# Earlier sums of |w1| and |w2|, V's rows between W_out's blocks, and a new order of the third product's forms

### What does this kernel compute?

```python
# x: (4, 4096, 2048); W_qkv: (2048, 6144); w1, w2: (5632, 2048); w3: (2048, 5632)
def attn(x, W_qkv, W_out, b_out):        # 16 heads of 128; each row attends over its own heads
    q, k, v = split((x @ W_qkv).reshape(b, s, 3, 16, 128))
    scores = einsum('bshd,bsHd->bshH', q, k) / sqrt(128)
    w = softmax(scores, axis=-1)
    return einsum('bshH,bsHd->bshd', w, v).reshape(b, s, 2048) @ W_out + b_out

def quantize(w):                         # to -1, 0, 1
    gamma = mean(abs(w))
    return clip(round(w / (gamma + 1e-8)), -1, 1)

def ffn(x, w1, w2, w3):
    hidden = sigmoid(x @ quantize(w1).T) * (x @ quantize(w2).T)
    return hidden @ quantize(w3).T

x = x + layernorm(attn(layernorm(x), W_qkv, W_out, b_out))
x = x + layernorm(ffn(layernorm(x), w1, w2, w3))
```

### Which lines change?

The table of sums begins at V's unit 12 and not 28; it has 64 jobs by the end of V (28 before), 126 by the end of the first QK stage (104 before), 176 at the end. x tiles 8 to 11 are asked for some units earlier and tiles 12 to 15 keep or change places a little later; for t = 8 VectorE copies the turned tile 7 before it takes tile 8's statistics. The queue of W_out's four blocks has rows of V in between: block 0, V rows 32 to 35, blocks 1 and 2, rows 36 to 39, block 3, the rest. The forms of w3 lie in other tiles of the store, and the first half's are loaded in another order with other waits. The late pieces are loaded in halves into three tiles of 1,024 columns, and their forms alternate between two tiles.

```diff
@@ gam_count
-    if pu < 28:
+    if pu < 12:
         return 0
     if pu < 64:
-        return (pu - 27) * 28 // 36
+        return (pu - 11) * 64 // 52
     if pu < 128:
-        return 28 + (pu - 63) * 76 // 64
-    return min(2 * GJ, 104 + (pu - 127) * 72 // 58)
+        return 64 + (pu - 63) * 62 // 64
+    return min(2 * GJ, 126 + (pu - 127) * 50 // 58)
-X_AFTER = {3: 7, 14: 8, 16: 9, 18: 10, 20: 11, 24: 12, 29: 13, 33: 14, 37: 15}
+X_AFTER = {3: 7, 8: 8, 10: 9, 12: 10, 16: 11, 29: 12, 33: 13, 37: 14, 41: 15}
-PLACE = ({"p1": 0, "p5": 1, "p2": 2, "p6": 3, "p4": 4, "p3": 5, "p7": 6},
-         {"p1": 7, "p5": 0, "p2": 1, "p6": 2, "p3": 3, "p7": 5, "p4": 6})
+PLACE = ({"p1": 0, "p5": 3, "p2": 1, "p6": 4, "p3": 6, "p7": 2, "p4": 5},
+         {"p1": 7, "p5": 0, "p2": 3, "p6": 1, "p3": 6, "p7": 2, "p4": 5})
...
-    rp = AT("rp", [128, 2048], F32, 195584)
-    w3setB = AT("w3setB", [128, 7 * 512], BF16, 114176)
-    btmpB = AT("btmpB", [128, 2048], BF16, 121344)
+    rp = [AT(f"rp{i}", [128, 1024], F32, o) for i, o in enumerate((121344, 202752, 31744))]
+    w3late = [AT(f"w3late{i}", [128, 7 * 512], BF16, o) for i, o in enumerate((114176, 195584))]
+    btmpB = AT("btmpB", [128, 1024], BF16, 125440)
@@ sync_program
+            sy.wait_ge(S["w3_st"], 16 * MP)
+            sy.wait_ge(S["p4"], 84)
+            f_load(0, "p5")
             sy.wait_ge(S["p7"], 86)
...
             sy.wait_ge(S["p4"], 86)
             f_load(0, "p1")
-            sy.wait_ge(S["piece"], NP * PC_FFN)
-            f_load(0, "p5")
+            sy.wait_ge(S["piece"], NP * (PC_FFN - 2) + LT_PIECE + 1)
+            f_load(0, "p2")
+            sy.wait_ge(S["p4"], 87)
+            f_load(0, "p6")
+            sy.wait_ge(S["p6"], 88)
+            f_load(0, "p3")
             sy.wait_ge(S["w3_st"], 16 * PC_FFN)
-            f_load(0, "p2")
-            f_load(0, "p6")
+            f_load(0, "p7")
             sy.wait_ge(S["p4"], 88)
             f_load(0, "p4")
-            f_load(0, "p3")
-            f_load(0, "p7")
-            for pc in range(PC_FFN, 2 * MP):
-                sy.wait_ge(S["piece"], NP * (pc - 1) + (LT_PIECE + 1 if pc > PC_FFN else NP))
-                sy.dma_start(out=rp[:], in_=w3[pc // MP, pc % MP, :, :]).then_inc(S["rp_in"], 16)
-            sy.wait_ge(S["w3_st"], 16 * 2 * MP)
+            for j in range(2 * (2 * MP - PC_FFN)):
+                if j >= 3:
+                    sy.wait_ge(S["late"], NL * ((j - 3) // 2) + (2, 5)[(j - 3) % 2])
+                pc, h = PC_FFN + j // 2, j % 2
+                sy.dma_start(out=rp[j % 3][:], in_=w3[pc // MP, pc % MP, :, 1024 * h:1024 * (h + 1)]).then_inc(S[f"rp_in{j % 3}"], 16)
+            for i in range(2):
+                sy.wait_ge(S[f"late_st{i}"], 16 * (MP - PC_FFN // 2))
             f_load(1, "p1")
-            for p, freed in (("p5", "p1"), ("p2", "p5"), ("p6", "p2"), ("p3", "p6"), ("p7", "p3"), ("p4", "p7")):
+            for p, freed in (("p5", "p1"), ("p2", "p5"), ("p6", "p2"), ("p3", "p3"), ("p7", "p7"), ("p4", "p4")):
@@ gpsimd_program
-            for n in range(NB, 2 * NB):
+            def vg_load(n):
                 gp.wait_ge(S["att_m"], n - 3)
...
+            wo_load(0)
+            for n in range(NB, NB + 4):
+                vg_load(n)
+            wo_load(1)
+            wo_load(2)
+            for n in range(NB + 4, NB + 8):
+                vg_load(n)
+            wo_load(3)
+            for n in range(NB + 8, 2 * NB):
+                vg_load(n)
...
             def late_store(v, pos):
-                if v >= 1 and v < 8 and PC_FFN + 3 * (v - 1) + pos < 2 * MP:
-                    piece_store(PC_FFN + 3 * (v - 1) + pos, w3setB)
+                i = 3 * (v - 1) + pos
+                if 1 <= v < 8 and PC_FFN + i < 2 * MP:
+                    j, kk = divmod(PC_FFN + i, MP)
+                    gp.wait_ge(S["late"], NL * (i + 1))
+                    gp.dma_start(out=w3f[j, :, :, kk * 512:(kk + 1) * 512].rearrange("f p c -> p f c"),
+                                 in_=w3late[i % 2][:].rearrange("p (f c) -> p f c", f=7)).then_inc(S[f"late_st{i % 2}"], 16)
@@ vector_program
             for t in range(NT):
+                if t == 8:
+                    ln1_turned(t - 1)
                 ln1_stats(t)
-                if t >= 1:
+                if t >= 1 and t != 8:
                     ln1_turned(t - 1)
                 ln1_norm(t)
...
             def late_piece(v, pos):
-                pc = PC_FFN + 3 * (v - 1) + pos
-                if 1 <= v < 8 and pc < 2 * MP:
-                    p_steps(pc, 0, 7)
+                i = 3 * (v - 1) + pos
...
+                W = w3late[i % 2]
...
+                if i == 0:
+                    ve.wait_ge(S["p4"], 88)
+                if i >= 2:
+                    ve.wait_ge(S[f"late_st{i % 2}"], 16 * (i // 2))
+                for h in range(2):
+                    j = 2 * i + h
+                    part = W[:, 1024 * h:1024 * (h + 1)]
+                    ve.wait_ge(S[f"rp_in{j % 3}"], 16 * (j // 3 + 1))
...
+                    nc.vector.tensor_scalar(part, rp[j % 3][:], col(HP + 2), None, ALU.is_gt).then_inc(S["late"], 1)
+                    nc.vector.tensor_scalar(btmpB[:], rp[j % 3][:], col(HN + 2), None, ALU.is_lt).then_inc(S["late"], 1)
+                    ve.wait_ge(S["late"], NL * i + 3 * h + 2)
+                    nc.vector.tensor_tensor(part, part, btmpB[:], ALU.subtract).then_inc(S["late"], 1)
...
```

More of the change, by code:

```diff
@@ L103, in raw_index @@
     return first + 3 * (i - P0) + (1 - h)
-NS, NP = 10, 7
+NS, NP, NL = 10, 7, 10
 LT_STEP = (1, 4)
@@ L220, in build_program @@
     FO = [AT(f"fo{i}", [128, MP * 512], FP8, o) for i, o in
-          enumerate((80384, 91648, 138752, 127488, 36352, 47616, 102912, 114176))]
-    rp = AT("rp", [128, 2048], F32, 195584)
-    w3setB = AT("w3setB", [128, 7 * 512], BF16, 114176)
-    btmpB = AT("btmpB", [128, 2048], BF16, 121344)
+          enumerate((80384, 91648, 138752, 127488, 36352, 50688, 102912, 114176))]
+    rp = [AT(f"rp{i}", [128, 1024], F32, o) for i, o in enumerate((121344, 202752, 31744))]
+    w3late = [AT(f"w3late{i}", [128, 7 * 512], BF16, o) for i, o in enumerate((114176, 195584))]
+    btmpB = AT("btmpB", [128, 1024], BF16, 125440)
     fo = [AT(f"fout{i}", [128, 512], BF16, o) for i, o in enumerate(hoff)]
-    ftL = [AT(f"ftL{i}", [128, 1024], BF16, o) for i, o in enumerate((203776, 31744, 58880, 62976))]
-    ftR = [AT(f"ftR{i}", [128, 1024], BF16, o) for i, o in enumerate((205824, 33792, 60928, 125440))]
+    ftL = [AT(f"ftL{i}", [128, 1024], BF16, o) for i, o in enumerate((203776, 31744, 48640, 44544))]
+    ftR = [AT(f"ftR{i}", [128, 1024], BF16, o) for i, o in enumerate((205824, 33792, 62976, 125440))]
     xf = [AT("xfin0", [128, D], F32, 195584), AT("xfin1", [128, D], F32, 36352)]
@@ L492, in gpsimd_program, with wo_load @@
             gp.wait_ge(S["att_s"], NB)
-            for n in range(4):
+            def wo_load(n):
                 if n == 2:
@@ L528, in h_store, with piece_store @@
                              in_=ht[o][:].rearrange("p (q t) -> p q t", q=4)).then_inc(S[f"h_st{o}"], 16)
-            def piece_store(pc, buf):
+            def piece_store(pc):
                 gp.wait_ge(S["piece"], NP * (pc + 1))
@@ L533, in piece_store @@
                 gp.dma_start(out=w3f[j, :, :, kk * 512:(kk + 1) * 512].rearrange("f p c -> p f c"),
-                             in_=buf[:].rearrange("p (f c) -> p f c", f=7)).then_inc(S["w3_st"], 16)
+                             in_=w3set[:].rearrange("p (f c) -> p f c", f=7)).then_inc(S["w3_st"], 16)
             for u in range(88):
@@ L540, in gpsimd_program @@
                     if q == 0 and i > P0:
-                        piece_store(2 * (i - P0) - 1, w3set)
+                        piece_store(2 * (i - P0) - 1)
                     h_store(u - 1, 1, "c21", u // 2)
@@ L545, in gpsimd_program @@
                     if q == 1 and i >= P0:
-                        piece_store(2 * (i - P0), w3set)
+                        piece_store(2 * (i - P0))
                     if u == 87:
-                        piece_store(2 * (i - P0) + 1, w3set)
+                        piece_store(2 * (i - P0) + 1)
                     h_store(u, 2, "h12", u // 2 + 1)
@@ L970, in p_step @@
             def p_step(pc, s):
-                late = pc >= PC_FFN
-                W, bt, src = (w3setB, btmpB, rp) if late else (w3set, btmp, raw[pc % 2])
+                W, bt, src = w3set, btmp, raw[pc % 2]
                 W3 = W[:].rearrange("p (k c) -> p k c", k=7)
@@ L979, in p_step @@
                         ve.wait_ge(S["thr"], 4)
[L980 to L985, removed]
+                    ve.wait_ge(S[f"raw{pc % 2}"], 16 * (raw_index("piece", pc, pc % 2) + 1))
                     nc.vector.tensor_scalar(W[:, 0:2048], src[:], col(HP + 2), None, ALU.is_gt).then_inc(S["piece"], 1)
@@ L1118, in late_piece @@
             def late_piece(v, pos):
-                pc = PC_FFN + 3 * (v - 1) + pos
```

(22 more changed lines are left out.)

### What does the profiler show before the change?

One profiled execution on the slowest core, in us unless ns is written; L12 is line 12 of the kernel. 1 busy time (PEld: TensorE's weight loads), 2 busy tenths in 40 slices (PEclk: granted clock), 3 DMA queues, 4 the chain that ended last, 5 costly groups with the idle time before them and its releaser, 6 DMA issues.

```text
span 2885.6 us, 40221 instructions; the slowest of 8 cores (2825.7 to 2885.6 us)
## 1 busy us (share of the span) xinstructions
PE 2642.6 (92%) x12772; PEld 1218.5 (42%) x12772; DVE 1595.2 (55%) x2324; ACT 939.1 (33%) x2010; POOL 426.8 (15%) x740
## 2 busy tenths in 40 slices
PE   5899999799979977599999999999999789889998
PEld 2344444344435433244444444444444334334443
DVE  4213122244438644566666888888888356745444
ACT  0123333476626544345555222222222100001112
POOL 2000000000125312111111111111111111110111
PEclk8789999999989998799999999999999899999999
DMA  9445799999982477577777465656556667675564
GB/s 209 119 141 172 190 242 238 238 247 236 233 168 66 144 248 238 186 221 234 232 225 233 141 186 159 182 163 177 169 173 187 186 189 220 184 224 214 228 243 181
DMA packets 203165, 567.41 MB, mean 197 GB/s; under 512 B 39376, under 2 KB 95184, under 8 KB 174032
## 3 DMA queue, kind: packets, MB, share of 16 engines
q1 hardware_dynamic: 75600, 281.15, 28.6%
q10 hardware_dynamic: 59328, 181.69, 20.0%
q0 software_dynamic: 68032, 102.00, 19.2%
HBM read 517.31 MB, written 97.78 MB: 213 GB/s over the span
## 4 chain that ended last, share of the span: by engine, by line
PE 57%; DMA 29%; DVE 6%; ACT 3%; issue 3%; ACTq 0%; SPq 0%; POOL 0%; DVEq 0%; POOLq 0%
PE bank L1330 30%; DMA gslot<-w 12%; PE bank L1336 11%; PE bank L1213 8%; DMA g<-w 4%; PE bank L1290 4%; DMA w3f<-w3setB 4%; PE bank L1235 2%; ACT gslot L606 2%; DMA ytE<-y_scr 2%; DMA ytOa<-y_scr 2%; DMA hf<-hs 1%; DMA WV<-wv 1%; DMA Vb<-v_scr 1%; DMA fo<-w3f 1%
## 5 line engine op out<-in xcount | busy, mean ns | idle before, releaser
L1330 PE MATMUL bank<-xf,wset 128*128 128x512 f16 x4928 | 1075.9, 381 | 33.5 <-DVE wset L955 13.5
L1330 PEld LDWEIGHTS bank<-xf,wset 128*128 128x128 bf16 x4928 | 483.5, 98 | 624.5 <-issue 52.4
L1336 PE MATMUL bank<-fo,hf 128*128 128x512 fp8e4 x2464 | 543.8, 384 | 57.1 <-DMA fo<-w3f 30.5
L709 ACT ACTIVATE et<-bank 128x512 f32<-128x512 f32 x312 | 185.1, 593 | 880.1 <-PE bank L1336 472.5
L1235 PE MATMUL bank<-xT,wring 128*128 128x512 f16 x2048 | 452.9, 382 | 0.0
L1336 PEld LDWEIGHTS bank<-fo,hf 128*128 128x128 f16 x2464 | 242.7, 99 | 358.2 <-issue 75.8
L1235 PEld LDWEIGHTS bank<-xT,wring 128*128 128x128 bf16 x2048 | 200.1, 98 | 237.2 <-issue 6.6
L1213 PE MATMUL bank<-WV,xT 128*128 128x512 bf16 x1024 | 261.9, 424 | 21.9 <-DVE xT L804 18.9
L527 POOL DMA_DIRECT2D hs<-ht x176 | 147.9, 840 | 868.2 <-DVE ht L1078 589.3
L606 ACT ACTIVATE gslot<-gslot 128x1024 f32<-128x1024 f32 x176 | 185.7, 1055 | 252.1 <-DMA gslot<-w 244.1
L1213 PEld LDWEIGHTS bank<-WV,xT 128*128 128x128 f16 x1024 | 108.0, 106 | 168.4 <-issue 131.7
(11 more groups left out here) (124 smaller groups left out, 2166.9 us busy)
## 6 DMA issues: line engine op xcount, KB each, us to landing
raw<-w SPq DMA_DIRECT2D x112, 1024.0 KB, 6.2
gslot<-w ACTq DMA_DIRECT2D x176, 512.0 KB, 7.6
g<-w ACTq DMA_DIRECT2D x176, 256.0 KB, 4.5
hf<-hs ACTq DMA_DIRECT2D x60, 704.0 KB, 8.9
wring<-wqk POOLq DMA_DIRECT2D x64, 512.0 KB, 9.5
hs<-ht POOLq DMA_DIRECT2D x176, 128.0 KB, 4.2
fo<-w3f SPq DMA_DIRECT2D x14, 1408.0 KB, 10.9
xstg<-x SPq DMA_DIRECT2D x16, 1024.0 KB, 8.5
```

The lines of the kernel that those rows point to most:

```text
L709: nc.scalar.activation(eslot(g, x)[:], bank[:], AF.Copy).then_inc(S[("e1", "e5", "e2")[x]], 1)
L1330: mm = nc.tensor.matmul(bank[:], W[:, o:o + 128], X[:, 512 * k:512 * (k + 1)], start=(first and k == 0), stop=(k == 7), skip_group_check=True)
L1336: mm = nc.tensor.matmul(bank[:], H[:, 128 * k:128 * (k + 1)], F[:, 512 * k:512 * (k + 1)], start=(first and k == 0), stop=(k == MP - 1), s ...
```

### How long did it take before?

| | before |
|---|---|
| time, median of 3 runs (lowest to highest) | 2872.74 us (2869.18 to 2874.16) |
| the profiled execution's own time | 2887.27 us |
| its span on the slowest core, core 2 (all cores 2825.7 to 2885.6) | 2885.6 us |
| TensorE busy / VectorE / ScalarE / GpSimd | 2642.6 / 1595.2 / 939.1 / 426.8 us |
| DMA | 567.41 MB, mean 197 GB/s |
| load of a sum's operand (gslot<-w), issue to landing | 7.6 us, 512 KB, 176 times |
| load of a form (fo<-w3f), issue to landing | 10.9 us, 1408 KB, 14 times |
| one sum of 1,024 columns on ScalarE | 1055 ns |

### What was expected?

The prediction took TensorE to bound the kernel (2642.6 us busy of 2885.6) and summed -11 - 22 + 12 - 17 - 17 - 18 = -73, so 2800 us, range 2770 to 2838; faster 0.91, same 0.03, slower 0.06.

### What happened to the run time?

Run time went down by 4.0%.

| | before | after |
|---|---|---|
| time, us | 2870.96 (median of 4) | 2755.6 (median of 4: 2750.56, 2751.47, 2759.73, 2914.07) |
| ratio, 95% interval | | 0.9596 [0.9563, 0.963] |
| span of the slowest core in the profiled execution, us | 2885.6 (core 2) | 2749.0 (core 0) |
| mean span of the 8 cores in it, us | 2855.3 | 2738.4 |

In some executions, that of 2914.07 us among them, the cores of one die ran at a lower clock throughout; the ratio and all that follows use only other executions, or the cores of the other die.

The account below looks back on a forecast made before the run.

Parts of the forecast that it names:

- the premise of the sum: Whole kernel: TensorE is busy 2642.6 of 2885.6 us, so only its waits can be won; the change touches five.
- -17 for the waits for forms: Third product: 30.5 us wait for first forms shrinks, one form early, others no longer waiting for all pieces; -17 us.
- -18 for evictions behind late pieces: Third product: two late buffers and three half loads break the chain of load, forms, store; 20.9 us wait, -18 us.
- -17 for V's rows: Attention: 19.6 us wait for V's rows behind W_out's 16 MB; one block ahead instead of four gives -17 us.
- forecast -22: QK stages: 14 sums fewer in the first ease the DMA; waits of 15.1 us (E) and 12.8 (WT) shrink, -22 us.
- forecast -11: V's stage: swapped copy order and earlier x loads remove TensorE's 11.7 us wait for a turned x tile; -11 us.
- +12: V's stage: 36 more sums raise DMA from 147 to about 218 GB/s; late loads hold up V's evictions, +12 us.
- The rival: V's stage: ScalarE's sums pace TensorE, stage grows some 108 us, kernel about 2895 us; chance of slower 0.06.

### Why was the prediction wrong in size and right in direction?

The kernel became faster by 116 us (2870.96 to 2755.6, ratio 0.9596), where 73 had been summed up. **The main cause is that TensorE, which bounds the kernel, lost most of the waits that had been read from the profile, and with them slow matmuls behind them; the largest piece is the third product (that of w3), 607.6 to 553.7 us, and it went when this part of the change was made alone (604.5 to 551.7 us on four cores).** Which waits go was forecast well in the main. The step that failed is the premise of the sum, that only TensorE's waits are to be won, so that its matmuls take as long as before: in the third product they became 9.4 us shorter, and this had no term. What the slowest core has of the waits was not reckoned either.

- **Third product, forecast -17 for the waits for forms and -18 for evictions behind late pieces; it gave -53.9.** In the means of 8 cores the two waits fell as forecast, 25.4 to 8.0 us and 16.7 to 0. Mis-sized was the sum. Of the 53.9 us, 2 go with the clock of 0.81 that cores 0 and 1 had at the end before; the other six cores had 605.4 us and not 607.6. Some 4 us of waits for the sums of blocks of the hidden layer (hf) went as well, and the product's matmuls became 9.4 us shorter (545.2 us on those six cores, 535.8 after). About 4 us have no name. That the shorter matmuls belong to the waits was shown by putting four stops of 11.2 us into a stretch of the changed kernel that otherwise has no wait above 1 us: 44.8 us idle, and 8.6 us more of matmul time. Also, when the late pieces were made one at a time again, with the forms' tiles and order as changed, waits of 27.6 us came back and the matmuls took 546.4 us. In 5 us behind one stop, with TensorE always busy, the granted clock was 0.50, the level of 1.2 GHz; in the 90 us further behind it was 1.00, the level of 2.4 GHz. The Trainium skill, "TensorE: Matmul & The Clock Gate", section "The HAM clock gate", says the same of its two levels, "the default state is throttled, and activity releases the throttle"; the trace before agrees, with 7.44 us for 22 matmuls behind a wait of 4.81 us, at a clock of 0.68, and 4.91 us for the next 22 at 1.00.
- **How the third product's gain falls on its two halves was read from waits, and that is not how they add.** Before, the first late piece was stored 71.1 us after the product's first matmul (core 2), after the change 47.4 (core 0): -23.6, the earlier forms with what lies on their way. From the first to the last of the 16 stores it was 210.4 and is 170.4 us: -40. The rest of the product took 328.2 and takes 336.0: +8. Before, each piece waited for the store of the one ahead (57.2 us on VectorE), 14.03 us a piece; now a piece comes every 11.36 us, close to a third of the 35 us that TensorE takes for a group with three pieces. With the pieces one at a time in the changed kernel the product took 597.4 us; that chain had 15.57 us a piece, slower than the old one, so it shows the cause but not how much of the 53.9 us is its part.
- **W_out's stretch, forecast -17 for V's rows; it gave -22.7 (352.4 to 329.7 us).** The order did it: with the order changed alone the wait was 3.2 us at most and the stretch 331.0 us; with the sums moved alone the wait stayed at 20.9 us and the stretch at 352.1. The term credited 17 of 19.6 us, with a remainder behind one block of which 1.5 us at most came, and nothing for slow matmuls. It also named half of the mechanism: the rows were not only behind W_out's blocks in the queue. GpSimd, which asks for both, first stood 33.13 us at a wait for QK's last matmul ahead of the third block (core 2; 26 to 43 us on the 8 cores), and the new order asks for the first of these rows ahead of that wait. No run parts the two. The Trainium skill, "DMA: Bandwidth & Descriptors", section "Two DMAs through the same engine are not ordered", has descriptors of one queue on one DMA engine start in order; the 21.4 to 28.3 us from asking for the rows to their landing, behind two blocks asked for just before, agree.
- **The QK stages, forecast -22; in the mean they gave -24.8 and on the core that was slowest -36.4 (275.6 to 239.2 us).** The term took 22 of 27.9 us of waits. All of it went, in the second QK stage: with the sums and x tiles alone it took 239.0 to 239.2 us on every core, where it had been 249.7 to 275.6. The forecast had put the gain into the first QK stage, by the 14 sums fewer there. That stage is 224.5 us in both kernels; the waits stood behind it, where 50 sums are left of 72.
- **V's stage, forecast -11 and +12.** The waits for turned tiles fell from 20.2 to 9.1 us in the mean, -11. Evictions held up by sums, the +12, are there, but smaller: 12.3 us on the slowest core, 0.7 to 9.5 on the others, 6.9 in the mean. The rival, that the sums set the pace of the whole stage, did not come: it took 283.3 us. So the stage gave -6 on the six cores whose clock was undisturbed in the profile before (288.9 us), and not +1. The 147 GB/s from which the +12 was worked out are those of core 2, at the lower clock; from 56 to 288 us the six cores moved 164 to 169, and the slowest core after moves 244. Cores 2 and 3 took 320 and 317 us there, which the change did not cure: with V's stage as before and only V's rows moved all 8 cores took 288.6 to 291.1 us.
- **The slowest core.** The sum took one core's rows as they stood and asked nothing of the spread. In 13 executions of the kernel before the slowest core is 25 us above the mean of the 8, in three of the kernel after 14. The gain of the mean is 108 us (2846.7 to 2738.8); the spread gives most of the rest. It came with the sums, as with them alone the distance was 9 us in two executions. How is open: in the profiled execution before, core 2 was 30 us above the mean, 24 of them in V's stage at the clock of 0.81 and 12 in the second QK stage, with -5 in the others. In the profiled executions with the earlier sums alone and with the whole change no core had that clock; whether the sums have a part in that is not shown.

Put together: the third product missed by 17 us (51.7 where 35 were forecast), V by 7, W_out by 6, QK by 3, the spread by 11, less 2 for the products of w1 and w2, which makes 42 where 43 us were missed (116 less 73).

### What carries over to other kernels?

When the engine that sets the time is TensorE, count a wait of some 11 us as its idle time and about 2 us more of slow matmuls behind it (2.2 in the four stops), and look at the busy time of the matmuls, not only at their waits, when a change is judged. Loads that only have to be done some time go where the DMA has room (164 to 169 GB/s in V's stage against 238 in QK). What is needed first goes ahead of bulk in the same queue, and ahead of the waits of the engine that asks for it (33.13 us here). A chain of load, work and store with one buffer set its own pace here (14.03 us a piece); with two buffers and half loads the pieces came as TensorE's groups asked for them (11.36). And look at the clock of every core before its rows are put into a sum.

### What did the runs show of the hardware that was not expected?

Where the DMA was busy for 0.95 of the time (the second QK stage before, core 2), the same stage took 249.7 to 275.6 us on the 8 cores; with 0.88 (after) it took 239.0 to 239.2 on all of them:

```profile
544.00:820.00 276.00, 247.33 (x1395) 122.08 (x1394) 111.76 (x287) 171.08 (x482) 19.00 (x36) 0.96 0.95 235
...
501.00:740.00 239.00, 239.00 (x1394) 120.04 (x1392) 111.41 (x287) 140.98 (x420) 27.59 (x52) 1.00 0.88 202
```

So the fuller DMA went with 10.6 us more on the fastest core and 36.4 on the slowest. The stage also had 22 sums more on ScalarE then, and no run parts the two.

In the profiled execution before, two cores of one die had a granted clock of 0.79 and 0.81 in a part of V's stage in which TensorE was always busy, with the other six at 1.00. Rows for cores 0, 2 and 3, the same stretch (clock is third from the end):

```profile
115.00:180.00 65.00, 64.68 (x321) 30.44 (x325) 9.79 (x18) 10.93 (x19) 3.05 (x8) 1.00 0.46 125
...
115.00:180.00 65.00, 64.99 (x240) 26.59 (x241) 4.14 (x7) 8.36 (x14) 3.06 (x6) 0.79 0.31 85
115.00:180.00 65.00, 65.00 (x261) 27.58 (x260) 5.49 (x10) 8.97 (x15) 1.52 (x4) 0.81 0.29 85
```

Other pairs had it elsewhere in the same execution: cores 6 and 7 in the products of w1 and w2, cores 0 and 1 at the end. Rows for cores 6 and 0:

```profile
1190.00:1310.00 120.00, 117.54 (x448) 48.53 (x447) 69.36 (x86) 53.73 (x131) 14.67 (x17) 0.81 0.61 190
...
2776.00:2854.00 78.00, 74.36 (x283) 30.46 (x281) 31.95 (x37) 13.26 (x14) 7.88 (x17) 0.81 0.42 160
```

The matmuls in such a stretch are slower although TensorE hardly waits: core 6 is busy for 117.54 of the 120 us and gets through 448, core 4 through 541 in the same stretch at a clock of 0.99. It enters the mean of a stage like a wait does (607.6 us for the third product with cores 0 and 1, 605.4 without). No experiment was made on it; its cause stays open.
